# Range one-hots read by VectorE from PSUM, slot and bias products in four column groups, six columns a tile

### What does this kernel compute?

```python
    def _L1_gnn_ref(hx, edgefeats, edge_src, edge_dst, fnet_w1, fnet_b1, fnet_w2, fnet_b2, gru_w_ih, gru_w_hh, gru_b_ih, gru_b_hh):
...
        w = jax.nn.relu(edgefeats @ fnet_w1 + fnet_b1) @ fnet_w2 + fnet_b2
        W = w.reshape(-1, nc, nc)
...
        for _ in range(NREPEATS):
            xj = hx[edge_src]
            m = jnp.einsum('ei,eio->eo', xj, W)
            agg = jax.ops.segment_sum(m, edge_dst, num_segments=n_nodes)
            agg = agg * inv_deg[:, None]
            hx = _gru_cell(agg, hx, gru_w_ih, gru_w_hh, gru_b_ih, gru_b_hh)
        return hx
    edge_index = jnp.stack([src, dst])
    x = _layernorm(x + _L0_gnn_ref(x, edge_index, L0_gnn_W1, L0_gnn_b1, L0_gnn_W2, L0_gnn_b2), axis=-1)
    x = _layernorm(x + _L1_gnn_ref(x, edge_attr_13, src, dst, ...), axis=-1)
```

### What was edited?

The window of a tile's nodes goes from 7 columns to 6 (and that of a run of three tiles from 18 to 16). ScalarE copies the window one-hots of a chunk once more, from SBUF to a PSUM bank, and VectorE's `widen` reads them there; the bank comes from `sum_bank`, of which there is now one. ScalarE copies the window of chunk c+1 after the sums of chunk c. The slot products and the bias products write four column groups of 32 instead of one block of 16 rows; `fold`, four identities on top of each other, takes the place of the identity in `turn_slots` and adds the four. The picked candidate rows lie table-major instead of feature-major, the parts of the table are contiguous and the second key takes 12 tables for 13.

```diff
@@ -20,7 +20,7 @@
 
 LS = NT + 1
 AC = NT * P
-W = 18
+W = 16
 
 POOL_T = (6, 6)
 PE_MAX = CH - min(POOL_T)
...
@@ -28,7 +28,7 @@
 PAIRS = (PE_MAX + 1) // 2
 KEYS, LOWS = 2, 13
 EC = PE_MAX * P
-WIN = 7
+WIN = 6
 SLOTS = CH * WIN
 SPAN = 64
 BLK = 458
...
@@ -77,14 +77,14 @@
         hidden_ring = [carve(CW) for s in range(4)]
         key_row = [carve(EC // 2).bitcast(f16) for s in range(4)]
         key_hot = [carve(KEYS * EC // 2).bitcast(bf16) for s in range(2)]
-        picked = carve(PE_MAX * FEAT * LOWS).rearrange("p (j f b) -> p j f b", f=FEAT, b=LOWS)
+        picked = carve(PE_MAX * FEAT * LOWS).rearrange("p (j b f) -> p j b f", f=FEAT, b=LOWS)
         xsrc_rows = [carve((CH + 1) * FEAT) for s in range(4)]
         xsrc = [row.rearrange("p (j f) -> p j f", f=FEAT) for row in xsrc_rows]
         window_all = carve(CHUNKS * SLOTS)
         low_hot = carve(CHUNKS * PE_MAX * (LOWS + 1) // 2).bitcast(bf16).rearrange("p (j b) -> p j b", b=LOWS + 1)
         window = [carve(SLOTS) for s in range(2)]
         sums_sb = [carve(TW + XC) for s in range(2)]
-        msg_sb = [carve(SLOTS, FEAT) for s in range(2)]
+        msg_sb = [carve(SLOTS) for s in range(2)]
         slots_sb = [carve(FEAT, SLOTS) for s in range(2)]
         place = [carve(SPAN, SLOTS) for s in range(2)]
         x1 = carve(NT * FEAT).rearrange("p (t f) -> p t f", f=FEAT)
...
@@ -173,7 +173,7 @@
         bank = [psum[i // 2][:, (i % 2) * 512:(i % 2) * 512 + 512] for i in range(8)]
         adj_sum = [bank[u][:, 0:LS * W].rearrange("p (l n) -> p l n", n=W) for u in range(PER)]
         mlp_bank, base_bank, xw_bank, count_bank = bank[4:6], bank[4:6], bank[6], bank[7]
-        sum_bank, slot_bank, place_bank, pick_bank = bank[0:2], bank[2], bank[3], bank[4:8]
+        sum_bank, window_bank, slot_bank, place_bank, pick_bank = *bank[0:4], bank[4:8]
 
         tables = [None] + [nc.dram_tensor(f"table_dram{k}", [P, NT * FEAT], f32).ap() for k in range(1, 5)]
         rows = [None] + [t.rearrange("p (t f) -> (p t) f", f=FEAT) for t in tables[1:]]
...
@@ -467,18 +466,22 @@
                 if g == 0:
                     act.wait_ge(window_ready, c + 1)
                 nc.scalar.activation(window[s], window_all[:, ds(c * SLOTS, SLOTS)], ACT.Copy).then_inc(window_copied, 1)
+                if g > 0 or later(c, 1):
+                    act.wait_ge(xwin_ready, c + g * CHUNKS)
+                act.wait_ge(window_copied, c + (1 + g * CHUNKS))
+                nc.scalar.activation(window_bank[:, 0:SLOTS], window[s], ACT.Copy).then_inc(window_shown, 1)
 
             def copy_sums(g, c, s):
                 act.wait_ge(summed, c + (1 + g * CHUNKS))
                 if later(c, 2):
                     act.wait_ge(slotted, c + (g * CHUNKS - 1))
-                nc.scalar.activation(sums_sb[s], sum_bank[s][:, 0:TW + XC], ACT.Copy).then_inc(sums_copied, 1)
+                nc.scalar.activation(sums_sb[s], sum_bank[:, 0:TW + XC], ACT.Copy).then_inc(sums_copied, 1)
 
             def copy_msg(g, c, s):
                 act.wait_ge(slotted, c + (1 + g * CHUNKS))
                 if later(c, 2):
                     act.wait_ge(slot_turned, c + (g * CHUNKS - 1))
-                nc.scalar.activation(msg_sb[s], slot_bank[0:FEAT, 0:SLOTS], ACT.Copy).then_inc(msg_copied, 1)
+                nc.scalar.activation(msg_sb[s], slot_bank[:, 0:SLOTS], ACT.Copy).then_inc(msg_copied, 1)
 
             def copy_slots(g, c, s):
                 act.wait_ge(slot_turned, c + (1 + g * CHUNKS))
...
@@ -500,11 +503,14 @@
                     if ph == DEG:
                         steps_of_two(act, keep_adjacency)
                     elif ph >= GRU1:
+                        copy_window(g, 0, 0)
+
                         def step(c, s, r, n):
-                            copy_window(g, c, s)
                             if later(c, 2):
                                 copy_slots(g, c - 2, s)
                             copy_sums(g, c, s)
+                            if within(c, 1):
+                                copy_window(g, c + 1, 1 - s)
                             if later(c, 1):
                                 copy_msg(g, c - 1, 1 - s)
                         steps(act, step)
...
@@ -707,11 +713,11 @@
                     dve.wait_ge(pick_done, pairs_until(g, c) + (j // 2 + 1))
                     low = low_hot[:, ds(c * PE_MAX + j, m), 0:LOWS]
                     nc.vector.tensor_tensor(
-                        picked[:, j:j + m, :, :], pick_bank[j // 2][:, 0:m * LOWS * FEAT].rearrange("p (j f b) -> p j f b", j=m, f=FEAT),
-                        low.rearrange("p j (o b) -> p j o b", o=1).to_broadcast([P, m, FEAT, LOWS]), ALU.mult
+                        picked[:, j:j + m, :, :], pick_bank[j // 2][:, 0:m * LOWS * FEAT].rearrange("p (j b f) -> p j b f", j=m, f=FEAT),
+                        low.rearrange("p j (b o) -> p j b o", o=1).to_broadcast([P, m, LOWS, FEAT]), ALU.mult
                     ).then_inc(picked_low, pair_count(s, j))
                 dve.wait_ge(picked_low, pairs_until(g, c) + PAIRS)
-                nc.vector.tensor_reduce(xsrc[r][:, POOL_T[s]:CH, :], picked[:, 0:mine, :, :], AX.X, ALU.add).then_inc(xsrc_ready, 1)
+                nc.vector.tensor_reduce(xsrc[r][:, POOL_T[s]:CH, :], picked[:, 0:mine, :, :].rearrange("p j b f -> p j f b"), AX.X, ALU.add).then_inc(xsrc_ready, 1)
 
             def split(of, to, left, made, link):
                 link(nc.vector.tensor_copy(to(0), of))
...
@@ -729,14 +735,13 @@
             def widen(g, c, s, r, n):
                 dve.wait_ge(gathered[g][r], n * (16 * POOL_T[s]))
                 dve.wait_ge(xsrc_ready, c + (1 + g * CHUNKS))
-                if g == 0:
-                    dve.wait_ge(window_ready, c + 1)
+                dve.wait_ge(window_shown, c + (1 + g * CHUNKS))
                 if later(c, 2):
                     dve.wait_ge(summed, c + (g * CHUNKS - 1))
                 nc.vector.tensor_tensor(
                     xwin[s].rearrange("p (j n i) -> p j n i", n=WIN, i=FEAT),
                     xsrc[r][:, 0:CH, :].rearrange("p j (o i) -> p j o i", o=1).to_broadcast([P, CH, WIN, FEAT]),
-                    window_all[:, ds(c * SLOTS, SLOTS)].rearrange("p (j n o) -> p j n o", n=WIN, o=1).to_broadcast([P, CH, WIN, FEAT]),
+                    window_bank[:, 0:SLOTS].rearrange("p (j n o) -> p j n o", n=WIN, o=1).to_broadcast([P, CH, WIN, FEAT]),
                     ALU.mult).then_inc(xwin_ready, 1)
 
             def over_nodes(row, tiles):
...
@@ -783,8 +788,7 @@
             for ph in range(DEG, GRU2 + 1):
                 g = ph - GRU1
                 if ph >= GRU1:
-                    by_feature = table_all.rearrange("p (a b) f -> p a f b", a=KEYS)
-                    split(by_feature, lambda k: parts[:, k, :, :, :], picked[:, 0:KEYS, :, :], parts_ready, link)
+                    split(table, lambda k: parts[:, k, :, :], z, parts_ready, link)
                     link(nc.vector.memset(acc, 0.0))
                     dve.wait_ge(gates_kept, g + 1)
                     link(nc.vector.tensor_tensor(gate_h, gate_h, over_nodes(bhh[:, :], NT), ALU.add))
...
@@ -1008,17 +1011,18 @@
                 for j in range(CH - POOL_T[s]):
                     if j % 2 == 0 and later(c, 1):
                         pe.wait_ge(picked_low, pairs_until(g, c) + (j // 2 + 1 - PAIRS))
-                    to = pick_bank[j // 2][:, (j % 2) * LOWS * FEAT:(j % 2 + 1) * LOWS * FEAT]
-                    for a in range(KEYS):
+                    at = (j % 2) * LOWS * FEAT
+                    for a, (t0, t1) in enumerate(((0, LOWS), (LOWS, NT))):
                         for k in range(3):
-                            last = mm(to, key_hot[s][:, a * EC + j * P:a * EC + (j + 1) * P], parts[:, k, a, :, :],
-                                      start=(a == 0 and k == 0), stop=(a == KEYS - 1 and k == 2))
+                            last = mm(pick_bank[j // 2][:, at:at + (t1 - t0) * FEAT], key_hot[s][:, a * EC + j * P:a * EC + (j + 1) * P],
+                                      parts[:, k, t0:t1, :], start=(a == 0 and k == 0), stop=(a == KEYS - 1 and k == 2),
+                                      skip_group_check=True)
                     if j % 2 == 1 or j == CH - POOL_T[s] - 1:
                         last.then_inc(pick_done, pair_count(s, j))
 
             def window_sums(g, c, s, r, n):
-                if later(c, 2):
-                    pe.wait_ge(sums_copied, c + (g * CHUNKS - 1))
+                if later(c, 1):
+                    pe.wait_ge(sums_copied, c + g * CHUNKS)
                 pe.wait_ge(gathered[g][r], n * (16 * POOL_T[s]))
                 pe.wait_ge(window_copied, c + (1 + g * CHUNKS))
                 pe.wait_ge(xsrc_ready, c + (1 + g * CHUNKS))
...
@@ -1027,12 +1031,12 @@
                 for j in range(CH):
                     win = xwin[s][:, j * WIN * FEAT:(j + 1) * WIN * FEAT].rearrange("p (n i) -> p n i", i=FEAT)
                     for q in range(4):
```

(49 more changed lines are left out.)

1 line of the change is left out of this document (removed).

### Where does the old version spend its time?

How to read it: one execution, slowest core, us unless ns; L and a number is a source line. 1 busy time by engine, 2 the same in 40 slices (tenths; PEclk the granted TensorE clock), 3 DMA queues, 4 the chain that set the end, 5 groups by cost and what they waited for, 6 DMA issues and landing times.

```text
span 1400.4 us, 66551 instructions
## 1 busy us (share of the span) xinstructions
PE 1234.6 (88%) x26926; PEld 1045.9 (75%) x26927; DVE 1136.6 (81%) x1959; ACT 308.0 (22%) x762; POOL 771.9 (55%) x700
## 2 busy tenths in 40 slices
PE   2877787675899999999999996999999999999994
PEld 1555555564788888888888875888888888888884
DVE  8888899636888888888888874888888888888873
ACT  0766667400111111111111111011111111111111
POOL 0000000002777777777777761777777777777760
PEclk9999999887999999999999995999999999999995
DMA  2222222202232222222222211232222222222200
GB/s 59 79 85 81 79 85 81 85 17 73 59 69 64 62 62 62 62 62 64 69 67 62 62 37 50 51 65 64 62 62 68 68 64 62 62 62 64 73 16 7
DMA packets 75982, 87.10 MB, mean 62 GB/s; under 512 B 18600, under 2 KB 60417, under 8 KB 75905
## 3 DMA queue, kind: packets, MB, share of 16 engines
q1 hardware_dynamic: 53632, 80.22, 19.3%
q0 software_dynamic: 22272, 5.75, 5.4%
HBM read 71.30 MB, written 14.60 MB: 61 GB/s over the span
## 4 chain that ended last, share of the span: by engine, by line
PE 45%; POOL 23%; issue 14%; ACT 7%; DVE 7%; ACTq 2%; DMA 1%; DVEq 1%; POOLq 0%; SPq 0%
POOL arena L429 23%; PE psum L1014 19%; ACT arena L457 7%; PE psum L1046 7%; PE psum L1030 6%; PE psum L1002 3%; PE psum L1035 2%; PE psum L1154 2%; DVE rings L640 1%; ACTq L450 1%; PE psum L1059 1%; PE psum L990 1%; PE psum L1050 1%; PE psum L941 1%; PE psum L984 1%
## 5 line engine op out<-in xcount | busy, mean ns | idle before, releaser
L429 POOL DMA_INDIRECT arena<-table_dram,arena x696 | 771.7, 1109 | 587.1 <-DVE arena L673 340.8
L1014 PE MATMUL psum<-rings,arena 128*128 128x208 bf16 x5568 | 522.0, 254 | 6.2 <-DVE arena L681 5.8
L1014 PEld LDWEIGHTS psum<-rings,arena 128*128 128x128 bf16 x5568 | 493.1, 98 | 19.7 <-issue 6.5
L709 DVE TENSOR_TENSOR arena<-psum,arena 128x416 f32<-128x416 f32 x464 | 251.6, 585 | 34.4 <-PE psum L1014 27.6
L736 DVE TENSOR_TENSOR arena<-arena 128x1568 f32<-128x1568 f32 x116 | 207.9, 1792 | 19.1 <-issue 8.9
L714 DVE TENSOR_REDUCE arena<-arena 128x128 f32<-128x1664 f32 x116 | 218.8, 1886 | 4.0
L1046 PE MATMUL psum<-arena,w2q 128*16 128x98 f32 x928 | 180.8, 350 | 1.7 <-issue 1.7
L1030 PE MATMUL psum<-arena 128*32 128x28 f32 x12992 | 169.0, 197 | 14.3 <-DVE arena L736 8.6
L457 ACT ACTIVATE arena<-psum 128x468 f32 x272 | 159.2, 585 | 69.0 <-ACT arena L457 41.9
L1030 PEld LDWEIGHTS psum<-arena 128*32 128x32 f32 x12992 | 142.6, 109 | 32.3 <-issue 21.5
L1046 PEld LDWEIGHTS psum<-arena,w2q 128*16 128x16 f32 x928 | 94.3, 109 | 45.0 <-issue 1.8
(11 more groups left out here) (155 smaller groups left out, 850.4 us busy)
## 6 DMA issues: line engine op xcount, KB each, us to landing
arena<-keys_dram SPq DMA_DIRECT2D x116, 256.0 KB, 3.4
arena<-hidden_dram SPq DMA_DIRECT2D x116, 224.0 KB, 2.6
hidden_dram<-fresh SPq DMA_DIRECT2D x68, 192.0 KB, 1.9
arena<-table_dram,arena POOLq DMA_INDIRECT x696
edges_sb<-in_edge_t SPq DMA_DIRECT2D x68, 78.0 KB
table_dram<-rings SPq DMA_DIRECT2D x4, 200.0 KB, 1.9
fresh<-in_dst SPq DMA_DIRECT2D x1, 408.0 KB
gidx<-in_src SPq DMA_DIRECT2D x1, 408.0 KB
```

Source lines behind the costliest of these rows:

```text
L429: pool.indirect_dma_start(out=xsrc[r][:, j, :], out_offset=None, in_=rows[ph], in_offset=bass.IndirectOffsetOnAxis(ap=idx[r][:, j:j + 1], ...
L709: nc.vector.tensor_tensor(picked[:, j:j + m, :, :], pick_bank[j // 2][:, 0:m * LOWS * FEAT].rearrange("p (j f b) -> p j f b", j=m, f=FEAT) ...
L1014: last = mm(to, key_hot[s][:, a * EC + j * P:a * EC + (j + 1) * P], parts[:, k, a, :, :], start=(a == 0 and k == 0), stop=(a == KEYS - 1 a ...
```

### What were the times without the change?

| what | value |
|---|---|
| median time | 1401.4 us |
| the profiled execution's own time | 1402.22 us |
| its span | 1400.4 us |
| PE (TensorE) busy | 1234.6 us, 88% |
| DVE (VectorE) busy | 1136.6 us, 81% |
| ACT (ScalarE) busy | 308.0 us, 22% |
| POOL (GpSimd) busy | 771.9 us, 55% |
| mean granted TensorE clock | 0.955 of full speed |

### Faster or slower?

Faster: a run takes 6.1% less time than it did.

The changed kernel takes 1314.11 us (median, 1312.17 to 1317.69) against 1400.54 us for the one before: a ratio of 0.9386, 95% interval 0.9355 to 0.9418, or 86.4 us less. The profiled execution took 1314.73 us, with a span of 1312.9 us.

A forecast was written before the change was run, and what follows sets the result against it. GpSimd and TensorE were taken to bind the message rounds together before, GpSimd alone after, at 7.65 to 7.75 us a chunk. 1401.4 − 81 (rounds) − 8 (adjacency) = 1312 us; forecast 1314 us, between 1288 and 1345.

The forecast's parts named there:

- The main cause: Message rounds: GpSimd (8.39 us a chunk) and TensorE bind together; one multiply operand in PSUM ends the gathers' 1.99 us stretch.
- TensorE's part: Message rounds: four slot products fall from 1.53 to an estimated 0.6 us, TensorE to about 7.2 us a chunk.
- The cuts of picks: TensorE in the message rounds: picks lose 0.16 us of columns a chunk, the window products of 1.46 us perhaps 0.1.
- VectorE loses 0.2 us, about 6.9 busy: Message rounds: VectorE handles 1344 elements for 1568, saving 0.2 us a chunk from 7.07 us busy.
- the strongest way to a slower kernel: Strided reads lengthen L709 and reduction by half, 2.1 us a chunk; VectorE 9.2 us, time near 1480 us; slower 0.04.
- GpSimd binds: Message rounds: GpSimd sets every chunk at about 7.65 to 7.75 us, 81 us less over 116 chunks.
- The adjacency stage: 68 comparisons of 1247 ns handle 1800 elements for 2100: 8 us less if VectorE binds there.
- The new waits: VectorE's wait over ScalarE's copies, about 1.3 us, ends before VectorE arrives; the single sum bank is copied during slot products and picks.

### Why was the prediction right in its time, and half right in its reasons?

**The main cause was named rightly.** The changed kernel is 86.4 us faster, and most of that comes from two limits that were lifted together. The forecast said that GpSimd (8.39 us of gathers a chunk) and TensorE (8.24 us) bound together, and that both had to fall. VectorE's window multiply read both operands from SBUF, and a gather that GpSimd issued under it took 1.99 us instead of 0.95: it ended only 0.82 us after the multiply had, like all 38 gathers that started under it in 900 to 1220 us. With the window one-hots read from PSUM, gathers take 0.96 us on average instead of 1.11. With all of the change but this one operand, the kernel took 1381.9 us: 68 of the 86 us are gone and both message rounds are as long as before. With this part alone (seven columns, slot products in one block, the old layout) it took 1390.3 us, because TensorE, 98% busy, then sets the chunk at 8.36 and 8.49 us, about the old 8.51 and 8.45. So the PSUM operand was necessary and far from sufficient.

The Trainium skill, "SBUF — State Buffer", section "Who interferes with whom", says that a VectorE instruction with two SBUF inputs contends with a GpSimd instruction that reads SBUF, and that one with a single SBUF input, outside the modes that use both of VectorE's ports, does not. The page does not say whether an indirect gather is such a GpSimd instruction; the traces show that it behaves like one, with 1.99 us against 0.94 us for the gather under the multiply.

**TensorE's part was right in kind and too small in size.** The forecast gave the four slot products 0.6 us for 1.53; in four column groups they take 0.36 us, and TensorE's busy time a chunk came to 6.88 us (288.36 / 320 of 7.63) for the 7.2 forecast. With these products put back into one block alone they take 1.23 us, and the kernel 1343.6 us, 29 us more. The cuts of picks (4.39 to 4.24 us) and window products (1.46 to 1.34 us) came about as forecast.

**The step that failed: "VectorE loses 0.2 us, about 6.9 busy".** VectorE did lose 0.25 us in the window multiply, but the new layout makes its reduction step over 64 bytes from one element to the next, where they lay side by side. The same 1664 elements take 2.99 us for 1.89, 1.10 us more in each chunk. VectorE's busy time came to 8.02 us a chunk in the first round and 7.56 in the second. (That is less than 7.07 - 0.25 + 1.10 = 7.92 because its instructions' records now overlap more: at 1057.61 us the multiply starts while the copy of the indices lasts until 1057.89.) The forecast named the new layout as the strongest way to a slower kernel, and gave a slower kernel a chance of 0.04: it feared for the masking multiply and the reduction alike, half as long again each. The 9.2 us that it had for VectorE in that case are 7.07 + 2.1; from its own 6.9 they would be 9.0, which is 0.59 x 116 = 68 us more for the rounds and about 1460 us for its 1480. The masking multiply stayed at 0.58 us; it reads and writes in one order, before and after. With the old layout (and the 13th table) put back alone the reduction took 1.89 us and the kernel 1275.9 us, so the layout costs 38 us of what the rest of the change brings, for 0.15 us a chunk of TensorE's picks.

The Trainium skill, "SBUF — State Buffer", section "Door 1: The DMA port swizzle", has in a note that SBUF is read in lines of 16 bytes and that each access which crosses to a new line pays a penalty. The measured 1.79 ns an element at a step of 64 bytes, against 1.13 ns side by side, agrees with it; the note gives no time, and no run here varied the step further, so that it is the line and not another cost of the step is not shown.

**So "GpSimd binds" held for one round of two.** The forecast put every chunk at 7.65 to 7.75 us. The second round came to 7.63 us, where six gathers of 0.966 us and six times 0.30 us of issue make 7.60, and GpSimd waited for nothing beyond that issue; VectorE with 7.56 us of work (316.94 / 320 of a chunk) stood right beside it. In the first round VectorE also makes the masks and windows, two instructions of about 0.24 us each that the forecast did not count since it took VectorE's work from the second round, and the chunk took 8.12 us. That GpSimd is the floor under VectorE was shown twice: the old layout shortened the first round by 29 us and the second by only 5, and with one gather in six left out on top of it both rounds fell again, to 1241.6 us. The rounds gave 66 us where 81 were forecast. That the time came out in the middle of the range in spite of this is in part luck, as follows.

**The adjacency stage gave what the rounds lacked.** The forecast took 8 us for it, from the one comparison on VectorE (1.25 to 1.09 us); the first pick starts 19.6 us earlier. That is 0.27 us a chunk (3.37 to 3.10) for the 0.16 of the comparison. A chunk there hangs on ScalarE's four copies of the sums above all: in the chain of waits before, 40 to 240 us, they make 42% and the comparison 9%. The copies fell from 0.585 to 0.540 us each with the narrower windows, by an estimate 4 x 0.045 x 68 = 12 us, and only VectorE's instruction was priced. With seven and eighteen columns put back alone the stage was 18.6 us longer, so the columns did it; how it divides between the copies, the comparison and the matmuls was not tried. The two errors, 15 us too much for the rounds and 12 us too little for the stage, nearly cancel, and the 1314 us of the forecast owe part of their closeness to that.

**The new waits were harmless, as forecast.** Two things could have cost time: VectorE's multiply waits for ScalarE's copy to PSUM, and TensorE's window sums wait until the single bank has been copied. The multiply idled 0.1 us in all over 116 chunks, and before the window sums TensorE waited for that multiply (70.4 us in all) and for its own issue, never for the copy of the sums before.

### What carries over to other kernels?

When two engines are each within 0.2 us of a chunk's time of 8.4, price the chunk of every engine after the change and take the largest, stage by stage; here undoing one of three parts (the PSUM operand, the six columns, the column groups) gave back 68, 52 or 29 us, though the whole brought 86, and undoing a fourth, the layout, won 38 more. Count in a row of one round only what that round does: a second round without the first one's set-up work hides an engine's true limit. A new layout is paid for at every reader: look for the one whose innermost step is no longer one element, and if one engine's gain from it is 0.15 us, keep the old layout where the other loses 1.1.

### What did the runs show of the hardware that was not expected?

- An indirect gather that GpSimd starts while VectorE multiplies two SBUF operands is held, not slowed: all 38 in 900 to 1220 us of the kernel before ended 0.81 to 0.83 us after the multiply, and took 1.45 to 2.33 us. With one operand in PSUM they took 0.94 to 0.95 us.
- A reduction over 1664 fp32 elements takes 2.99 us with 64 bytes from element to element and 1.89 us with 4, while a multiply from PSUM that changed its layout on both sides alike kept its 0.58 us.
- Four products of 84 columns that read one fp32 in 16 bytes took 1.23 us one after another (eight passes of 154 ns) and 0.36 us in four column groups, 3.4 times less.
- VectorE's key comparison (a tensor_scalar on 16-bit data) also lengthens a gather, though by less: 1.07 us for 0.94 in the timeline above. In the changed kernel the copy of six indices behind it took 0.36 us on average for 0.18 before, and in the timeline it ends when that gather ends (1057.90 us), as if it had waited for it. No run tried this by itself.
